# Expert stages of a four-layer network: norm and gates prepared one image ahead, all low parts on DVE

**Profile.** The page is one execution under the profiler, slowest core; times in us unless marked ns, Lnnn a source line. Parts: engine busy times, 40 slices in busy tenths (PEclk is TensorE's granted clock), DMA queues, the critical chain, the costliest instruction groups (busy, mean ns, idle before and its releaser), DMA issues.

```text
span 1511.2 us, 21163 instructions
## 1 busy us (share of the span) xinstructions
PE 1157.1 (77%) x5466; PEld 849.0 (56%) x5466; DVE 1147.8 (76%) x3662; ACT 819.9 (54%) x1335; POOL 467.7 (31%) x338
## 2 busy tenths in 40 slices
PE   4678888789999458899988899997254452499888
PEld 2377877766666436666656666664132231366665
DVE  6577677767877776877764587778999999778784
ACT  1233344358887215878821588886233343277776
POOL 3345335323333102333320233335140405033332
PEclk9777778679999656999989999997575666599999
DMA  4200000000000100000010000000000000000000
GB/s 96 24 20 1 1 0 0 1 1 1 1 0 1 32 1 0 1 1 0 1 32 1 0 1 1 0 1 1 0 1 0 0 0 0 0 6 7 11 11 11
DMA packets 15192, 10.08 MB, mean 7 GB/s; under 512 B 12268, under 2 KB 13853, under 8 KB 15109
## 3 DMA queue, kind: packets, MB, share of 16 engines
q1 hardware_dynamic: 15108, 9.12, 2.8%
HBM read 7.15 MB, written 1.57 MB: 6 GB/s over the span
## 4 chain that ended last, share of the span: by engine, by line
DVE 41%; PE 35%; issue 17%; ACT 3%; POOL 2%; DVEq 1%; DMA 0%; ACTq 0%; POOLq 0%; SPq 0%
PE PS L473 4%; PE PS L475 3%; PE PS L474 3%; PE PS L1369 3%; PE PS L1366 3%; PE PS L1367 3%; DVE nwt L394 2%; DVE stats L403 2%; DVE nwt L413 2%; DVE stage L423 2%; PE PS L1320 2%; DVE arena_r L1355 2%; DVE nwt L392 2%; DVE nwt L393 2%; DVE T L1382 2%
## 5 line engine op out<-in xcount | busy, mean ns | idle before, releaser
L1355 POOL TENSOR_TENSOR arena_r<-hid,arena_r 128x512 fp32r<-128x512 f32 x192 | 246.7, 1285 | 683.4 <-ACT arena_r L1350 683.4
L1355 DVE TENSOR_TENSOR arena_r<-PS,arena_r 128x512 fp32r<-128x512 f32 x192 | 132.7, 691 | 121.8 <-ACT arena_r L1350 114.1
L473 PE MATMUL PS<-xh,w1h 96*128 96x512 f32 x384 | 178.5, 465 | 30.1 <-DVE arena_r L1355 29.7
L1345 ACT ACTIVATE hid<-PS,b 128x512 f32<-128x512 f32 x192 | 131.9, 687 | 71.9 <-PE PS L475 68.3
L475 PE MATMUL PS<-xl,w1h 96*128 96x512 f32 x384 | 156.7, 408 | 0.0
L474 PE MATMUL PS<-xh,w1l 96*128 96x512 f32 x384 | 156.2, 407 | 0.0
L1369 PE MATMUL PS<-arena_r,w2h 128*96 128x512 f32 x384 | 153.9, 401 | 1.9 <-DVE arena_r L1355 1.5
L1366 PE MATMUL PS<-arena_r,w2h 128*96 128x512 f32 x384 | 154.7, 403 | 0.0
L1367 PE MATMUL PS<-arena_r,w2l 128*96 128x512 f32 x384 | 153.7, 400 | 0.0
L1345 ACT ACTIVATE PS<-PS,b 128x512 f32<-128x512 f32 x192 | 125.2, 652 | 22.8 <-PE PS L475 18.0
L1382 DVE SCALAR_TENSOR_TENSOR T<-PS,gout,T 128x96 f32<-128x96 f32 (+1 forms) x480 | 118.2, 309 | 10.8 <-PE PS L1320 10.5
(11 more groups left out here) (292 smaller groups left out, 2760.6 us busy)
## 6 DMA issues: line engine op xcount, KB each, us to landing
arena<-in_L_ffn_w_dram SPq DMA_DIRECT2D x8, 576.0 KB, 5.7
arena<-in_x_dram SPq DMA_DIRECT2D x4, 384.0 KB, 5.2
out_dram<-arena SPq DMA_DIRECT2D x8, 192.0 KB, 2.1
arena<-arena SPq DMA_DIRECT2D x24, 16.0 KB, 2.9
arena<-in_L_conv_conv_w_dram SPq DMA_DIRECT2D x1, 324.0 KB, 3.0
arena<-in_L_conv_w_qkv_dram SPq DMA_DIRECT2D x1, 108.0 KB
w1raw<-in_L_conv_w_qkv_dram SPq DMA_DIRECT2D x1, 108.0 KB, 2.4
arena<-in_L_ffn_b_dram SPq DMA_DIRECT2D x4, 6.0 KB
```

The costliest lines, as they stand in the source:

```text
L473: pe.matmul(o, wh, ah, start=True, stop=False)
L1345: act.activation(full(k), PS[:, k % 3, :], ACT.Gelu, bias=b1[:, l, k:k + 1]).then_inc(s.gelu_done, 1)
L1355: engine.tensor_tensor(hidl[:, kk, :], full(k), hidh[:, kk, :].bitcast(F32), ALU.subtract).then_inc(s.lo_odd if k % 2 else s.lo_even, 1)
```

**Starting point.**

| what | value |
|---|---|
| median of 3 runs | 1515.24 us (1511.28 to 1518.79) |
| the profiled execution's own time | 1512.91 us |
| its span | 1511.2 us |
| mean granted TensorE clock | 0.836 |
| PE, DVE, ACT, POOL busy | 1157.1, 1147.8, 819.9, 467.7 us |
| POOL, low parts (x192) | 246.7 us, 1285 ns each |
| DVE, low parts (x192) | 132.7 us, 691 ns each |

**Computes.**

```
h   = layernorm(x)                         # per token, over 96 channels
s   = h @ gate_w + gate_b                  # 4 scores per token
p   = softmax(s); keep the 2 largest of 4, divide by their sum (+1e-9)
for e in 4 experts:
    u = gelu_tanh(h @ w1[e] + b1[e])       # 96 -> 384
    x = x + p[:, e] * (u @ w2[e] + b2[e])  # 384 -> 96
```

**Modification.** Norm and gates are made for an image (two chunks, 8 tiles) at once instead of for each chunk, one image ahead, in four input slots (`xh`, `xl`, `xh2`, `xl2`) instead of two. Their dependent chains are cut in pieces that are placed between the low parts. GELU always stays in PSUM, DVE makes the low parts of all 12 blocks, so POOL has no work in these stages, and every up product waits for the low part three blocks earlier. The loops over images are written out. The gate's arithmetic is shortened by two operations (the normalisation by the sum of four is folded into the last division). In the last layer the leaving chunk is turned through another bank, two blocks later.

```diff
-        gate = sb("gate", [P, 8, TPC * NE])
-        cmpb = sb("cmpb", [P, 3, TPC, NE, NE])
+        gate = sb("gate", [P, 8, IT * NE])           # IT = 2 * TPC
+        cmpb = sb("cmpb", [P, 3, IT, NE, NE])
...
+        xh2 = view_r([C, 2, CHUNK])
+        xl2 = view_r([C, 2, CHUNK])
...
+        def x_high(c):
+            return xh2[:, c % 2, :] if c // 2 % 2 else xh[0:C, c % 2, :]
...
         def ffn_up(pe, l, c, k):
...
-            if k % 2:
-                need(pe, s.gelu_done, NK * f + k - 2)
-            else:
-                need(pe, s.lo_odd, NK // 2 * f + (k - 3) // 2 + 1)
+            need(pe, s.lo_done, NK * f + k - 2)
...
-        def full(k):
-            return PS[:, k % 3, :] if k % 2 else hid[:, k // 2 % 3, :]
...
         def ffn_low(engine, f, k):
             engine.wait_ge(s.hi_done, NK * f + k + 1)
             kk = k % (DEPTH + 1)
-            engine.tensor_tensor(hidl[:, kk, :], full(k), hidh[:, kk, :].bitcast(F32), ALU.subtract
-                                 ).then_inc(s.lo_odd if k % 2 else s.lo_even, 1)
+            engine.tensor_tensor(hidl[:, kk, :], PS[:, k % 3, :], hidh[:, kk, :].bitcast(F32), ALU.subtract
+                                 ).then_inc(s.lo_done, 1)
...
         def ffn_vector(dve, l):
-                        if k % 2 == 0 and (k or tail):
-                            ffn_low(dve, f if k else f - 1, k - 1 if k else NK - 1)
...
-                            if k == 1:
-                                norm_stats(st, c + 1, n + 1)
-                            if k == 3:
-                                norm_rstd(st, 1e-5)
-                            if k == 4:
-                                norm_apply(st, c + 1, n + 1, 1 - j, 0)
-                            if k == 5:
-                                norm_apply(st, c + 1, n + 1, 1 - j, 1)
-                            if k == 8:
-                                ffn_take_low(dve, n + 1, 1 - j, NK * f)
-                            if k == 10:
-                                ffn_gate_first(gt, l, f + 1)
-                            if k == 11:
-                                ffn_gate_second(gt, f + 1, 1 - j)
...
+            for c in range(NCH):
+                for k in range(NK):
+                    if k == 1 and c:
+                        ffn_combine(dve, l, c - 1, 2)
+                    if k == 4 and c:
+                        ffn_combine(dve, l, c - 1, 3)
+                    if k == 7:
+                        ffn_combine(dve, l, c, 0)
+                    if k == 10:
+                        ffn_combine(dve, l, c, 1)
+                    if k or c:
+                        ffn_low(dve, f if k else f - 1, k - 1 if k else NK - 1)
...
+                    if prepares and c % 2 == 0:
+                        if k == (7 if c == 0 else 5):
+                            norm_stats(st, cn, nn + 1, IT)
+                        if k == 8:
+                            norm_rstd(st, eps, IT, (0,))
+                        if k == 9:
+                            norm_rstd(st, eps, IT, (1, 2))
+                        if k == 11:
+                            norm_rstd(st, eps, IT, (3,))
+                            norm_apply(st, cn, nn, 0, 0, 1)
+                    if prepares and c % 2 and k == 2:
+                        norm_apply(st, cn + 1, nn + 1, 1, 0, 1, TPC)
+                    if more and c % 2:
+                        if k == 1:
+                            ffn_take_low(dve, l, c + 1)
+                        if k == 5:
+                            ffn_take_low(dve, l, c + 2)
+                        if k == 7:
+                            ffn_gates(gt, l, b + 1, 0)
+                        if k == 8:
+                            ffn_gates(gt, l, b + 1, 1)
+                        if k == 9:
+                            ffn_gates(gt, l, b + 1, 2)
+                            ffn_gates(gt, l, b + 1, 3)
...
         def ffn_first_norm(dve, l):
-            norm_chunk(dve, 0, p_of(l), 0, 1e-5, p_of(l) - NCH * l)
+            norm_image(dve, 0, p_of(l), B * l, s.token_steps, 1e-5)
...
-                ffn_pool(pool, l)
```

More of the change, by code:

```diff
@@ L408, in norm_stats, with norm_rstd @@
             st.link(ins)
-        def norm_rstd(st, eps, count=TPC):
+        def norm_rstd(st, eps, count=TPC, parts=range(4)):
             dve = st.engine
             v, y, t1, t2 = (nwt[:, i, 0:count] for i in range(4))
-            st.link(dve.tensor_scalar(v, meanvar[:, 0:count, 1], eps, None, ALU.add))
-            newton_rsqrt(st, v, y, t1, t2)
+            for part in parts:
+                if part:
+                    newton_step(st, v, y, t1, t2)
+                else:
+                    st.link(dve.tensor_scalar(v, meanvar[:, 0:count, 1], eps, None, ALU.add))
+                    newton_start(st, v, y, t1)
         def norm_apply(st, c, n, slot, part, parts=2, first=0):
@@ L436, in norm_chunk, with norm_image @@
             st.close()
[L438 to L442, removed]
+        def norm_image(dve, b, n, index, sem=s.image_steps, eps=1e-6):
+            st = Steps(dve, sem, PREP_STEPS, index)
+            norm_stats(st, 2 * b, n + 1, IT)
+            norm_rstd(st, eps, IT)
             for j in range(2):
@@ L1225, in l0_pool, with x_low, ffn_take_low, ffn_take_high @@
                 pool.wait_ge(s.pads_zero, i + 1)
-        def ffn_take_low(dve, n, slot, xn_free):
+        def x_high(c):
+            return xh2[:, c % 2, :] if c // 2 % 2 else xh[0:C, c % 2, :]
+        def x_low(c):
+            return xl2[:, c % 2, :] if c // 2 % 2 else xl[0:C, c % 2, :]
+        def ffn_take_low(dve, l, c):
+            n = 16 * l + 8 + c
             dve.wait_ge(s.x_hi, n + 1)
[L1230 to L1234, removed]
+            need(dve, s.h_ready, NK * (NCH * l + c - 3))
+            dve.tensor_tensor(x_low(c), PS[0:C, TR, :], x_high(c).bitcast(F32), ALU.subtract).then_inc(s.x_lo, 1)
+        def ffn_take_high(act, l, c):
+            n = 16 * l + 8 + c
             act.wait_ge(s.turned, n + 1)
[L1236 to L1241, removed]
+            need(act, s.h_ready, NK * (NCH * l + c - 3))
+            act.activation(x_high(c), PS[0:C, TR, :], ACT.Copy).then_inc(s.x_hi, 1)
+        SC = CHUNK - 2 * NE * IT
+        def ffn_gate_tensor(pe, l, c):
+            n, lows, i = 16 * l + 8 + c, 16 * l + c, B * l + c // 2
             pe.wait_ge(s.x_hi, n + 1)
             pe.wait_ge(s.x_lo, lows + 1)
-            need(pe, s.gate_d, f)
-            if first:
+            if c % 2 == 0:
+                need(pe, s.gate_d, i)
+            if c == 0:
                 pe.wait_ge(s.t_done, n + 8)
             for t in range(TPC):
-                o = PS[:, OT, SC + 2 * NE * t:SC + 2 * NE * (t + 1)]
+                q = c % 2 * TPC + t
+                o = PS[:, OT, SC + 2 * NE * q:SC + 2 * NE * (q + 1)]
                 part = slice(t * P, (t + 1) * P)
-                pe.matmul(o, xh[0:C, slot, part], gwr[:, l, :], start=True, stop=False)
-                ins = pe.matmul(o, xl[0:C, slot, part], gwr[:, l, :], start=False, stop=True)
+                pe.matmul(o, x_high(c)[:, part], gwr[:, l, :], start=True, stop=False)
+                ins = pe.matmul(o, x_low(c)[:, part], gwr[:, l, :], start=False, stop=True)
             ins.then_inc(s.gate_scores, 1)
@@ L1276, in ffn_gate_second @@
[L1276 to L1293, removed]
@@ L1295, in ffn_gate_scalar, with ffn_gates @@
-        def ffn_gate_scalar(act, f):
-            act.wait_ge(s.gate_d, f + 1)
-            need(act, s.g_ready, f)
+        def ffn_gates(st, l, b, part):
+            dve, i = st.engine, B * l + b
+            if part == 0:
+                dve.wait_ge(s.gate_scores, 2 * i + 2)
+                sc = PS[:, OT, SC:SC + 2 * NE * IT].rearrange("q (t k) -> q t k", k=2 * NE)
+                st.link(dve.tensor_tensor(g3(0), sc[:, :, 0:NE], gb[:, l, :].unsqueeze(1).to_broadcast((P, IT, NE)), ALU.add))
+                st.link(dve.tensor_tensor(g3(1), sc[:, :, NE:2 * NE], g3(0), ALU.add))
+                st.link(dve.tensor_reduce(gsm[:, 0, :], g3(1), AX.X, ALU.max))
+                dve.tensor_tensor(g3(2), g3(1), gsm[:, 0, :].unsqueeze(2).to_broadcast((P, IT, NE)), ALU.subtract
+                                  ).then_inc(s.gate_d, 1)
+            if part == 1:
+                mine = g3(1).unsqueeze(3).to_broadcast((P, IT, NE, NE))
+                other = g3(1).unsqueeze(2).to_broadcast((P, IT, NE, NE))
+                st.mark(dve.tensor_tensor(cmpb[:, 0], other, mine, ALU.is_gt))
+                st.link(dve.tensor_tensor(cmpb[:, 1], other, mine, ALU.is_equal))
+                st.link(dve.tensor_tensor(cmpb[:, 2], cmpb[:, 1], lower[:].unsqueeze(1).to_broadcast((P, IT, NE, NE)),
+                                          ALU.mult))
+                st.link(dve.tensor_tensor(cmpb[:, 1], cmpb[:, 0], cmpb[:, 2], ALU.add))
+                st.link(dve.tensor_reduce(g3(3), cmpb[:, 1], AX.X, ALU.add))
+            if part == 2:
+                dve.wait_ge(s.gate_t, i + 1)
```

(168 more changed lines are left out.)

134 lines of the change are left out of this document (33 added, 101 removed).

**Effect.** Run time went down by 2.9%.

The changed kernel takes 1469.45 us (median of 4 runs, 1467.62 to 1484.26) against 1517.01 us before (4 runs, 1511.28 to 1519.81): ratio 0.971, 95% interval 0.967 to 0.975. It is faster, by about twice the forecast 25 us; 1469.45 lies in the stated range near its lower end.

The account below looks back on a forecast made before the run. The prediction took PE to set the pace in the expert stages. From 1515 us it took 22 us of PE's idle time and 4 us at stage starts: 1489, stated as 1490 us, 8 in 10 between 1466 and 1517.

Parts of the forecast that it names:

- PE sets the pace and its work doesn't change: Expert stages: PE, busy 42.3 of 45.4 us in the steady part, sets the pace; the change leaves its work as is.
- PE's idle time falls from 1.5 to 0.8 us a chunk, 22 us in all: Expert stages: PE, waiting mostly for DVE's low part, idles 0.8 instead of 1.5 us a chunk; over 32 chunks 22 us.
- DVE's load stays at 18 to 19 us a chunk: Expert stages: DVE gains 4.1 us of low parts, loses about 3.5 of norm and gate operations and 1.5 of stalls.
- POOL's stalls give back about 1.5 us a chunk: Norm chain and its like: DVE operations no longer held beside POOL's low part give back about 1.5 us a chunk.
- The slack of three banks carries a piece of 1.8 us, not more: Up products: about 3.2 us of work against some 5 for three blocks; a 1.8 us DVE piece fits, longer stalls PE.
- At each stage's start 1 us net: Four stage starts: gate chain leaves the front, about 5 us; norming two chunks adds about 2; 1 us net gain each.
- The way to the other side: Odd chunks: DVE's load of about 19.5 us paces all banks, chunk 22.3 us, kernel about 1531 us; slower 0.15.

**Why it came out faster, and by twice the forecast.**

The main cause: DVE was away too long, in norm and gate chains that POOL's operations made longer still, from work for which the others waited. PE waits for DVE directly, because a PSUM bank is free again only when its low part is made. It also waits through ACT, which stood 1.4 us in each chunk for the gates' argument out of DVE's gate chain and was then late with the copy that PE turns next. The change makes these absences short, and it does so by two things that need each other: the norm and gate chains are halved and cut in pieces, and POOL, which held single DVE operations until its own ended, is silent.

With the low parts of even blocks given back to POOL and the rest of the change kept the kernel took 1513.4 us (ratio 0.998), with all low parts moved to DVE and the chains left whole and in every chunk 1531.9 (1.011), and with both parts of the change 1469.45 (0.971). With POOL's mere presence added to the changed kernel, on data that nobody reads, it took 1551.2 us; with the pieces joined again, 1558.0. Either of the two disturbances alone costs more than the change gained.

The traces say where the time went. Over the four stages PE's idle time fell by 35.4 us, of which 18.5 were waits ahead of the turns of the experts' results (ACT's late copies), 9.9 waits ahead of the turn of the leaving chunk, and only 6.6 waits for low parts; its busy time fell by 19.2 us. Each part of the change alone also ends most of the waits behind ACT (to 8.0 and 6.6 us from 23.7), but brings others: 12.7 us for the second scaling with POOL at work, 59.4 instead of 29.8 us for low parts with the chains whole.

Step by step:

- *PE sets the pace and its work doesn't change.* Right. The chunks that carry no turns and gates are at 19.6 us with PE busy 18.6.
- *PE's idle time falls from 1.5 to 0.8 us a chunk, 22 us in all, since PE waits mostly for the low part.* This is the term that was mis-sized, and the wait that it named gave the smallest share. The 1.5 us came from a quiet stretch of the first stage. Over the four stages PE was idle 69.3 us, 2.2 us a chunk, and is now 33.9, 1.1 a chunk: 35 us. The waits for low parts gave 6.6 of them. Two others were left out: the turn of the leaving chunk in the last stage (9.9 us; moved alone, it gave 8.0 us of that stage and a ratio of 0.996) and ACT's late copies of the experts' results (23.7 us, now 5.2), late since ACT stood for the gates' argument. So the forecast had too much for the low parts (22 us for 6.6) and nothing for the other two (28.4 us); that these errors partly cancel is luck.
- *Nothing was put down for the clock.* Too little, by an estimated 13 us: time at 1.2 GHz in the stages fell from 48.5 to 22.0 us, and each microsecond at that level does the work of half a one. The rest of PE's 19 us less busy time is not explained.
- *DVE's load stays at 18 to 19 us a chunk, since 4.1 us are added and 5 taken.* The terms held and their sum was wrong: 17.9 us a chunk in the first stage before, with these terms, gives 17.0, not 18 to 19. Measured there are 16.8.
- *POOL's stalls give back about 1.5 us a chunk.* Near for DVE's own time: POOL beside the changed kernel adds 15.3 us to it in a stage of eight chunks, 1.9 a chunk. But what such a stall costs is not what DVE loses: the first stage grew by 21.1 us and the kernel by 82, since PE waits behind it and then runs at half clock.
- *The slack of three banks carries a piece of 1.8 us, not more.* The mechanism held: in the changed kernel an absence of 2.8 us (a piece of the gates and a combination) held PE for 1.0 us, and with the chains joined a block of 6.7 us held it for 4.1.
- *At each stage's start 1 us net, as the gate chain leaves the front and a second chunk is normed there.* Not seen. The first two chunks of the four stages took 193 us before and 182 after, 3 us less each time, but so did an average pair of the four chunks behind them. Outside the stages, the way from the first to the second grew from 84.0 to 86.1 us and that from the third to the fourth from 288.4 to 290.7, while that from the second to the third shrank from 76.6 to 73.7. Their time at 1.2 GHz moved the same way (66.3 to 70.7, 225.7 to 232.3 and 17.0 to 10.2 us), so the 2 us for the second chunk's norm aren't shown either.
- *The way to the other side: DVE's load in odd chunks paces every chunk at 22.3 us.* Odd chunks do take 22.0 us, almost all of it PE's own work (idle 0.2); the even ones take 19.6.

The written-out loops, which the forecast didn't weigh, bring nothing: alone they gave a ratio of 1.003 (0.999 to 1.007). How the gain divides between halving the chains and cutting them wasn't separated; only that the cuts are indispensable is shown. Nor did a run change the place of the gates' argument alone, so how much of ACT's lateness goes with its place and how much with POOL's hold is open.

**What to carry to other kernels.**

Where an engine frees the buffer that the busiest engine needs next, look at its longest absence from that work, and not only at its load: the changed kernel and the one with its chains joined have the same DVE load, 134.6 and 136.9 us of the first stage, and lie 89 us apart. Before an elementwise helper is put on POOL, look whether DVE has SBUF-only operations in the same stretch, and test the two halves of such a change together, as each alone may measure as nothing. Read idle time from whole stages, the last one too, and not from a quiet part of the first. Follow a wait one engine further back: what PE's rows put down to ACT began with DVE.

**What the runs showed of the hardware.**

- A DVE operation with both inputs in SBUF, or a scaling from SBUF to SBUF, that meets a 1.28 us POOL subtraction can be held until it ends: an operation of 182 ns took 1.27 us, one of 291 ns up to 1.42. Operations with an input in PSUM were not lengthened.
- The clock can fall after short pauses of PE. Waits of 0.19 and 1.01 us close together, with PE busy 0.81 of 2 us, were followed by 8 us at 0.50 to 0.73 of full speed. But in the kernel before a wait of 1.45 us, with PE busy 0.55 of 2 us, passed at 1.00, and so did the changed kernel's chunks with 0.2 to 1.0 us idle out of about 20. Which short pauses cost the clock the runs don't settle. TensorE: Matmul & The Clock Gate, of the Trainium skill (What's actually happening), says that "the default state is throttled, and activity releases the throttle"; the trace agrees for the release, with the full level back 8 us after the pause, PE busy throughout.
- The same code can meet another clock. Layer 0's mixing block is not touched by the change, yet the first expert stage began at 310.7 us before and at 319.8 after, with 131 and 147 us at 1.2 GHz between 60 us and that start. In the kernel before with only its loops written out these were 322.3 and 156, in the one with all low parts on DVE 308.9 and 119. The changed kernel with POOL beside it began at 312.6, with 137. So most of the 10.6 us that the change seems to lose outside the stages goes with the clock; its share in the medians is not known. The run-to-run spread goes with the clock too: three executions of the changed kernel took 1467.6 to 1470.0 us at a mean granted clock of 0.832 to 0.834, the fourth 1484.3 at 0.822. Of 25 executions of the kernel before the fastest, 1506.3 us, was at 0.842 and the slowest, 1523.9, at 0.830. What moves the clock from one execution to the next is open.
